# Key and query copies alternate between two engines, and the engines' orders written out as text, in a fused attention and feed-forward kernel

### What does this kernel compute?

```python
def reference(x, Wq, bq, Wk, bk, Wv, bv, Wp, bp, W, b, logits, u):
    a = layernorm(x)
    q, k, v = heads(a @ Wq + bq), heads(a @ Wk + bk), heads(a @ Wv + bv)
    att = einsum('bhtd,bhsd->bhts', q, k) / sqrt(64)
    att = softmax(where(tril * (cols % 4 != 3), att, -inf))
    y = einsum('bhts,bhsd->bhtd', att, v)          # heads joined again
    x = x + layernorm(y @ Wp + bp)
    idx = argmax(log_softmax(logits) + gumbel(u))  # one of 8 weight matrices
    return x + layernorm(layernorm(x) @ W[idx] + b[idx])
```

### What does the change do?

Before, the K and Q products of tiles with n = 0 and 1 were all copied by ScalarE, those of n = 2 alternated (even on ScalarE, odd on VectorE), and those of n = 3 were all copied by VectorE. Now n = 0 stays on ScalarE and n = 1, 2 and 3 alternate. The scheduler with its table of durations is gone: the orders of the five queues stand in the program as strings, one letter for a job with a count behind it, where the jobs of one kind keep their turn. The new strings differ from the scheduler's orders in the place of single jobs. The VectorE copies of the last group but one of value products get an explicit wait for the normalised tokens whose buffer they overwrite. What is allocated and what each job does is otherwise unchanged.

```diff
 def evictor(u):
     if u[0] == "V":
         return "dve"
     n = u[1] // 2 if u[0] == "K" else u[1]
-    if n == 3:
-        return "dve"
-    return "act" if n < 2 or u[2] % 2 == 0 else "dve"
+    return "act" if n == 0 or u[2] % 2 == 0 else "dve"
...
-def make_order():
-
-    jobs, lead, fills, attention = jobs_of()
-    queue, landed = lay_out(jobs, lead, fills, attention)
...
+NAMES = {
+    "pe": {"f": "fill", "q": "qk", "p": "pv", "t": "tailo", "a": "tailf"},
...
+ORDER = {
+    "pe": ("f43qqf7pfqqfppqppqfpqppqpqppqf12qppfpffpffpqf4pqqppffppffppqqpf10pffppqqppfffppqpf4pqppf4pqf4ppqpf4pqf4q"
+           "pqppf4ppf4pqppf4pqf4qppqf4ppqf4pppqfqpppf4qpqfpfffppqqpf4qffpffppqppfppqppqffppqfpfpqfqpfpffppqqppfpfqfp"
...
+           "pfqqfpfppqppqppfqppfqppfqppfppqffqppfqfppqppqppfqppfpqpffqpfqpfppqfpqfpqppqppfppqfpffpqfppfpqffpqppqppfp"
+           "qfpfqppqfppfqppqppfqppfqfppqppqppfqpfpqfppqfppqfpqpfpqpfpqpfqp6t4a4"),
...
+def in_order(engine, turn):
+
+    names, keys = NAMES[engine], {kind: iter(found) for kind, found in turn.items()}
+    text, queue = "".join(ORDER[engine]), []
+    for i, letter in enumerate(text):
+        if letter.isdigit():
+            continue
+        j = i + 1
+        while j < len(text) and text[j].isdigit():
+            j += 1
+        for _ in range(int(text[i + 1:j] or 1)):
+            kind = names[letter]
+            key = next(keys[kind])
+            queue.append((len(queue), *key) if kind == "fill" else (len(queue), kind, key))
+    return queue
+
+
+TURN = keys_in_turn()
+PE_Q, DVE_Q, ACT_Q, POOL_Q, SP_Q = [in_order(e, TURN[e]) for e in ("pe", "dve", "act", "pool", "sp")]
...
         def evict(u):
             ps = pj[bank(UNIT_N[u] - 1)]
+            if u[:2] == ("V", 6):
+                V.wait_ge(s_apply, 40 if u[2] < 2 else 38)
             V.wait_ge(s_unit, UNIT_N[u])
```

More of the change, by code:

```diff
@@ L78, in masked @@
     return parts[0][0] >= 6 * (k // 8)
[L81 to L84, removed]
 def pairs(units):
@@ L164, in slots @@
     return {"P": 16, "N": 1, "C": 1}.get(u[0], 8)
-def step_us(s):
-    return sum(w for _, _, w, _ in STEPS[s][1]) / 512
 def token_tiles():
@@ L224 @@
[L224 to L231, removed]
@@ L232 @@
[L232 to L239, removed]
@@ L242, in jobs_of @@
[L242 to L264, removed]
-        else:
[L266 to L269, removed]
@@ new lines, in evictor, with keys_in_turn, job, after_unit @@
+    return "act" if n == 0 or u[2] % 2 == 0 else "dve"
+LOADS = [("wk", 0, 0), ("wk", 0, 1), ("wk", 1, 0), ("wk", 1, 1), ("wv", 0, 0), ("wv", 0, 1),
+         ("wq", 0, 0), ("wq", 0, 1), ("wv", 1, 0), ("wv", 1, 1), ("wq", 1, 0), ("wq", 1, 1)]
+def keys_in_turn():
+    turn = {e: {} for e in ("pe", "dve", "act", "pool", "sp")}
+    def job(engine, kind, *keys):
+        turn[engine].setdefault(kind, []).extend(keys)
+    def after_unit(u):
+        if u[0] in "KQV":
+            job(evictor(u), "evict", u)
+        elif u[0] == "N":
+            job("dve", "square", u)
+            job("dve", "norm", u)
+            if u[1:] in (("Q", 0, 0), ("Q", 0, 1)):
+                job("dve", "bound", (0, u[3]))
+            if u[1:] in (("K", 3, 1), ("K", 5, 1), ("K", 7, 1)):
+                job("dve", "bound", (u[2] // 2, 2))
+        elif u[0] == "C":
+            job("dve", "cmax", u[1:])
+            job("act", "croot", u[1:])
+            job("dve", "negc", u[1:])
+        else:
+            job("dve", "zadd" if u[0] == "O" else "fadd", u[1:])
@@ L270, in jobs_of @@
     fills = [pieces(singles(second_half() + proj_units(1)) if t == 0 else proj_units(t + 1)) for t in range(3)] + [pieces(post_units())]
     lead = [("turnin", u[1]) if u[0] == "T" else ("unit", (u, 0, slots(u))) for u in lead_units()]
[L272 to L327, removed]
-                if v[1:] in (("K", 3, 1), ("K", 5, 1), ("K", 7, 1)):
-                    job("dve", "bound", (v[2] // 2, 2), ("norm", v))
-            elif v[0] == "C":
-                job("dve", "cmax", v[1:], ("made", v))
-                job("act", "croot", v[1:], ("cmax", v[1:]))
-                job("dve", "negc", v[1:], ("croot", v[1:]))
-            elif v[0] == "O":
-                s = v[1]
-                job("dve", "zadd", v[1:], ("made", v), ("x1", s - 1) if s else None, None if s else ("biases", 0))
-                if v[2]:
-                    job("dve", "zstat", s, ("zadd", v[1:]))
-                    job("pool", "zroot", s, ("zstat", s))
-                    job("dve", "x1", s, ("zroot", s), ("resid", s))
-                    job("dve", "xstat", s, ("x1", s))
-                    job("pool", "x1root", s, ("xstat", s))
-                    job("dve", "ln3", s, ("x1root", s), ("turn", s - 1) if s else None)
-                    job("sp", "turn", s, ("ln3", s), ("made", ("F", s - 2, 1)) if s >= 2 else None)
-            elif v[0] == "F":
-                s = v[1]
-                job("dve", "fadd", v[1:], ("made", v), ("final", s - 1) if s else None, None if s else ("bf", 0))
-                if v[2]:
-                    job("dve", "fstat", s, ("fadd", v[1:]))
-                    job("pool", "froot", s, ("fstat", s))
-                    job("dve", "final", s, ("froot", s))
-                    job("dve", "finish", s, ("final", s))
-                    job("sp", "store", s, ("finish", s))
-                    job("sp", "resid", s + 4, ("store", s))
@@ L355, in jobs_of @@
-    for i in range(2, 12):
-        job("pool", "load", i, ("weight", LOADS[i - 2]), ("load", i - 1) if i > 2 else None)
-    for c in range(8):
-        job("pool", "wp", c, ("made", ("Q", 3, 7)), ("exp", 2 * BASE[2] + 24 + 9 * c))
-    first = 2 * BASE[3]
-    for c in range(8):
-        job("pool", "wf", c, ("made", ("K", 7, 7)), ("exp", first - 32 + 5 * c))
-    job("sp", "bcol", 0, ("made", ("O", 3, 1)), ("bf", 0))
-    job("pool", "biasrow", 0, ("made", ("O", 3, 1)))
-    job("pool", "biasrow", 1, ("bcol", 0), ("biasrow", 0))
@@ L365, in jobs_of @@
-    job("sp", "brow", 0, ("biasrow", 1))
-    job("sp", "biases", 0, ("made", ("V", 7, 2, 1)))
-    for s in range(4):
-        job("sp", "resid", s, ("biases", 0), ("exp", first + 4 + 6 * s))
-    job("pool", "bf", 0, ("made", ("V", 7, 2, 1)), ("exp", first + 30))
-    job("dve", "ones", 0, ("apply", 39))
-    attention = []
-    for s in range(2 * NP):
-        k, parts = STEPS[s]
-        t, hp = k // 8, k % 8
-        new = s == 2 * FIRST[k]
-        opens = new and (hp == 0 or k == 4)
-        half = hp // 4 if t == 0 else 2
-        e = 3 if k == 0 else 7
-        job("pe", "qk", s, ("exp", s - 2) if s >= 2 else None,
-            *((("evict", ("K", 2 * t, e)), ("evict", ("K", 2 * t + 1, e)), ("evict", ("Q", t, e))) if opens else ()))
-        job("act", "exp", s, ("qk", s), ("exp", s - 1) if s else None, ("pv", (s - 4, 1)) if s >= 4 else None,
-            ("negc", (t, half)) if opens else None)
-        if masked(s):
-            job("pool", "mask", s, ("exp", s), ("load", 5), ("mask", s - 1) if s and masked(s - 1) else None)
-        which = (0, 1) if s + 3 < 2 * NP else (2,)
-        job("pe", "pv", (s, which[0]), ("mask" if masked(s) else "exp", s), ("ycopy", k - 1) if new and k else None,
-            ("ycopyb", k - 1) if new and k else None,
-            ("evict", ("V", 2 * t + 1, 2, 1)) if opens and k else None,
-            ("ones", 0) if opens and t == 3 else None,
-            *[("evict", ("V", p[0] // 3, p[0] % 3, 0)) for p in parts if k == 0],
-            *([cleared(i) for i in range(LEAD - 4, LEAD) if bank(i) > 1] if s == 0 else []))
-        if which[1:]:
-            job("pe", "pv", (s, 1), ("pv", (s, 0)))
-        if s < 3:
-            attention.append(("qk", s))
@@ L397, in jobs_of @@
-    for s in range(2 * NP):
-        if s + 3 < 2 * NP:
-            attention += [("pv", (s, 0)), ("qk", s + 3), ("pv", (s, 1))]
-        else:
-            attention.append(("pv", (s, 2)))
-    for k in range(32):
-        last = 2 * LAST[k] + 1
-        summed = ("pv", (last, 1 if last + 3 < 2 * NP else 2))
-        job("dve", "ycopy", k, summed, ("ynorm", (k - 2, 1)) if k >= 2 else None)
-        job("act", "ycopyb", k, summed, ("ynorm", (k - 2, 1)) if k >= 2 else None)
-        by = "sp" if k < 31 else "act"
-        job(by, "zrow", k, ("ycopy", k), ("ycopyb", k))
-        job("dve", "zinv", k, ("zrow", k))
-        job(by, "zout", k, ("zinv", k))
-        job(by, "zback", k, ("zout", k), ("ynorm", (k - 1, 1)) if k else None)
-        for hd in range(2):
-            job("dve", "ynorm", (k, hd), ("zback", k))
@@ L414, in jobs_of @@
-    for kind in IN_TURN:
-        keys = sorted(key for name, key in jobs if name == kind)
-        for before, key in zip(keys, keys[1:]):
-            jobs[kind, key][3].append((kind, before))
-    return jobs, lead, fills, attention
-URGENT = {"ycopy": 3.6, "evict": 2.8, "exp": 0.2, "mask": 12.7, "bound": 5.9, "cmax": 3.0, "croot": 5.2,
-          "negc": -9.1, "zrow": -5.4, "zinv": -0.4, "zout": 17.2, "zback": 9.9, "rstd": 0.5, "final": 2.6,
```

(189 more changed lines are left out.)

26 lines of the change are left out of this document (added), and 3 rows, old and new, of the table NAMES.

### What does the profiler show before the change?

One profiled execution on the slowest core, in us unless ns is written; L12 is line 12 of the kernel. 1 busy time (PEld: TensorE's weight loads), 2 busy tenths in 40 slices (PEclk: granted clock), 3 DMA queues, 4 the chain that ended last, 5 costly groups with the idle time before them and its releaser, 6 DMA issues.

```text
span 725.5 us, 17666 instructions; the slowest of 8 cores (718.7 to 725.5 us)
## 1 busy us (share of the span) xinstructions
PE 656.3 (90%) x5678; PEld 354.1 (49%) x5691; DVE 416.5 (57%) x744; ACT 514.9 (71%) x600; POOL 193.3 (27%) x367
## 2 busy tenths in 40 slices
PE   1599979999899999999999999989999999999956
PEld 1354434445565565455655554544555555555412
DVE  4356567987775443443242323474767767676396
ACT  3344254235678888789989998888789899889146
POOL 1112142334532322211212233341531331322100
PEclk9999999999999999999999999999999999999979
DMA  8999379775461311301122223442242233324314
GB/s 198 157 209 181 84 177 204 186 175 143 108 161 32 87 33 31 61 17 31 35 41 47 46 45 61 103 133 59 94 128 88 59 106 89 89 74 118 102 30 145
DMA packets 82470, 71.91 MB, mean 99 GB/s; under 512 B 61776, under 2 KB 68176, under 8 KB 82384
## 3 DMA queue, kind: packets, MB, share of 16 engines
q1 hardware_dynamic: 73088, 59.38, 31.5%
q0 software_dynamic: 8928, 11.14, 10.2%
q10 hardware_dynamic: 368, 0.27, 0.2%
HBM read 60.66 MB, written 8.52 MB: 95 GB/s over the span
## 4 chain that ended last, share of the span: by engine, by line
PE 61%; ACT 11%; DMA 10%; issue 8%; DVE 7%; POOL 3%; DVEq 0%; ACTq 0%; SPq 0%; POOLq 0%
PE pj L900 20%; PE yab L1026 18%; PE pj L945 11%; ACT Pr L1458 9%; PE sps L968 7%; DMA wkb<-wk 3%; DMA zb<-zscr 2%; POOL Pr L1605 2%; PE yab L945 2%; DMA wvb<-wv 1%; PE sps L970 1%; DMA xq<-xq 1%; PE pj L1077 1%; DMA zr<-yev 1%; PE pj L950 1%
## 5 line engine op out<-in xcount | busy, mean ns | idle before, releaser
L1458 ACT ACTIVATE Pr<-sps,negc 128x1024 bf16<-128x1024 f32 (+1 forms) x416 | 425.6, 1083 | 91.2 <-PE sps L970 86.7
L1026 PE MATMUL yab<-Pr,Vsb 64*65 64x512 bf16 (+3 forms) x1900 | 265.1, 344 | 12.5 <-ACT yev L1465 4.9
L1026 PEld LDWEIGHTS yab<-Pr,Vsb 64*65 64x65 bf16 x1900 | 117.4, 106 | 103.3 <-issue 57.8
L968 PE MATMUL sps<-QY,Ksb 64*128 64x512 bf16 (+2 forms) x480 | 152.9, 340 | 4.6 <-ACT Pr L1458 3.1
L970 PE MATMUL sps<-QY,Ksb 64*128 64x512 bf16 (+2 forms) x480 | 153.9, 342 | 0.0
L1605 POOL TENSOR_TENSOR Pr<-Pr,mk_sb 128x172 bf16<-128x172 bf16 x192 | 105.1, 566 | 169.8 <-ACT Pr L1458 168.9
L1230 DVE TENSOR_TENSOR QY<-yev,zb 64x512 bf16<-64x512 f32 x64 | 45.7, 713 | 43.6 <-DMA zb<-zscr 42.6
L968 PEld LDWEIGHTS sps<-QY,Ksb 64*128 64x128 bf16 x480 | 43.9, 94 | 52.5 <-issue 28.8
L900 PE MATMUL pj<-wpb,QY 64*128 64x512 bf16 x384 | 54.6, 376 | 0.8 <-DVE ff L1285 0.5
L1132 DVE TENSOR_TENSOR Vsb<-pj,bvb 128x512 bf16<-128x512 f32 x44 | 29.1, 686 | 36.6 <-PE pj L900 30.2
L970 PEld LDWEIGHTS sps<-QY,Ksb 64*128 64x128 bf16 x480 | 43.8, 94 | 1.2
(11 more groups left out here) (190 smaller groups left out, 834.8 us busy)
## 6 DMA issues: line engine op xcount, KB each, us to landing
xin<-xkv SPq DMA_DIRECT2D x21, 512.0 KB, 4.5
xr<-xq SPq DMA_DIRECT2D x16, 512.0 KB, 3.6
zb<-zscr SPq DMA_DIRECT2D x31, 256.0 KB, 3.7
xin<-xq SPq DMA_DIRECT2D x12, 512.0 KB, 5.0
out<-xr SPq DMA_DIRECT2D x12, 512.0 KB, 2.7
wkb<-wk POOLq DMA_DIRECT2D x4, 512.0 KB, 12.1
wvb<-wv POOLq DMA_DIRECT2D x4, 512.0 KB, 8.1
wqb<-wq POOLq DMA_DIRECT2D x4, 512.0 KB, 12.2
```

The lines of the kernel that those rows point to most:

```text
L968: PE.matmul(sps[s % 2][:, 0, off:off + w], Ksb[0:64, g, hp, kc:kc + 128], QY[0:64, t, hp, n0:n0 + w], start=True, stop=True, tile_position ...
L1026: mm = PE.matmul(yab[0:65, 512 * hd + n0:512 * hd + n0 + w], Vsb[64 * row:64 * row + 64, c, 65 * h:65 * h + 65], Pr[64 * row:64 * row + 64 ...
L1458: A.activation(out=Pr[:, s % 4, :, 0:wide], in_=sps[s % 2][:, :, 0:wide], func=AF.Exp, bias=negc[:, k:k + 1], scale=0.125).then_inc(s_exp, 1)
```

### How long did it take before?

| | before |
|---|---|
| median of 3 runs | 730.04 us (729.83 to 730.88) |
| profiled execution | 726.94 us, span of its slowest core 725.5 us |
| cores' spans | 718.7 to 725.5 us |
| TensorE busy | 656.3 us (90%) |
| ScalarE busy | 514.9 us (71%) |
| VectorE busy | 416.5 us (57%) |
| GpSimd busy | 193.3 us (27%) |
| chain that ended last | PE 61%, ACT 11%, DMA 10%, issue 8%, DVE 7%, POOL 3% |

### What happened to the run time?

The edit saved 0.66% of the run time.

The changed kernel takes 725.52 us (median of 4 runs, 724.85 to 726.77) against 730.46 us for the kernel before on the same chip: a ratio of 0.9934, 95% interval 0.9917 to 0.9952. The profiled execution took 725.67 us, its slowest core 724.3 us.

A forecast was written before the change was run, and what follows sets the result against it. The prediction took TensorE to bound the kernel where the copies move. About 5.5 us of waits removed, less some 2 us for delayed exponentials, gave 730.0 - 3.5 = 726.5 us, range 720.5 to 731.5.

The forecast's parts named there:

- TensorE bounds the kernel, and a gain comes out of its idle time: Where the copies move, TensorE is busy 53.2 and 53.0 of 55 us; gain only from its few idle microseconds, head or end.
- four waits: TensorE's larger explicit waits, 105 to 655 us: 3.0 + 2.8 + 2.7 + 2.3 = 10.8 us, about 5.5 us removable.
- The copies go to the busier engine and buy a bank that is free 0.6 us earlier: Tiles 2 and 4: 12 copies each change engine, about 7 us; paired copies side by side free both banks 0.6 us earlier.
- The price of exponentials that stand behind a copy on ScalarE: Some 2 us taken back for exponentials behind a copy on ScalarE, which has 5 us idle in 55.
- The strongest way to the other side: Each of 12 copies moved to ScalarE delays exponentials 0.58 us, TensorE lacks other work: 7 us lost, 737 us; slower overall 0.23.
- The head and the end stay as they are: At the kernel's head and end, the diff was said to leave loads and chains as they are; no size given.
- The sum, 5.5 - 2 = 3.5 us: Whole kernel: about 5.5 us of waits removed, some 2 us taken back for delayed exponentials, net 3.5 us, giving 726.5 us.
- The range of 720.5 to 731.5: Whole-kernel time range around the 726.5 us forecast; chances 0.63 faster, 0.14 within 0.2%, 0.23 slower.
- That the new orders matter more than the copies: Between 105 and 655 us, moving single jobs was to take about 5.5 us off TensorE's waits, mattering more than the copies.

### Why the prediction came out right, and what it missed

The main cause of the measured gain (730.46 to 725.52 us) is that TensorE waits less during the attention (17.3 us idle in the second to fourth tile before, 10.6 after), through the new order and the alternating copies together, and the gain is small because misplaced jobs at the end give most of it back. By medians of the cores the second, third and fourth tile became 3.1, 4.5 and 3.2 us shorter, together 10.8, and the time from the last exponential to the end 11.1 us longer, 63.8 instead of 52.7.

The two causes were separated in kernels with plain transfers in place of the 46 transposing ones. There the start and the four tiles took 672.0 us in the kernel before, 658.9 with the new orders and the copies on their old engines, and 655.6 with the copies alternating too; the end took 52.7, 63.4 and 63.4 us. So the new orders won 13.1 us and lost 10.7 again, and the copies won 3.3. The three kernels took 728.2, 727.4 and 725.6 us: the orders won the most by far, but of what is left the copies' part is the larger, as far as times that scatter by some microseconds from run to run can tell.

The start and the first tile together became 1.9 us shorter by medians (84.2 + 113.0 against 79.0 + 120.1) and 6.1 in the pair with plain transfers (84.1 + 111.6 against 81.3 + 120.5). They vary by some microseconds from core to core, and the new order does some of their work before the first exponential or in the second tile instead, so how much of the net 4.9 us belongs to them stays open within those bounds.

Point by point:

- **TensorE bounds the kernel, and a gain comes out of its idle time.** Right. Between 325 and 380 us it went from 53.0 to 54.2 us busy of 55. TensorE's idle time in the four tiles fell from 7.2, 4.6, 5.0 and 7.7 us to 6.7, 2.4, 1.5 and 6.7 (medians of the cores). That is 6.7 of the 10.8 us won from the second tile on; the rest must lie in starts of matmuls that follow closer on one another, which the modelled ends count as busy: the fourth tile has as many weight loads as before, within 2 of 2561, and became 3.2 us shorter with 1.0 us less idle time. Of four waits that the prediction added up to 10.8 us (masks, output copies on two engines, query copies on VectorE), 3.8 us were left. It had left out one of the same size, 2.8 us in 15 short waits of score products for an exponential, of which 0.3 us were left.
- **The copies go to the busier engine and buy a bank that is free 0.6 us earlier.** Right as far as the waits show it, and it depends on the order around it. With the new orders and the copies put back on their old engines, the third tile's attention took 147.9 us instead of 144.1, and no other stage changed by more than 0.6 us; 2.3 us of it are TensorE's waits for query and key copies on VectorE, each at most 0.6 us, which are gone when the copies alternate. With the old orders and the copies alternating, the kernel took 740.1 us against 728.2: TensorE's waits for copies on VectorE between 80 and 225 us grew from 2.7 to 8.6 us.
- **The price of exponentials that stand behind a copy on ScalarE, put at 2 us.** Not seen. In the new orders the copies brought 3.8 us net in the tile where ScalarE got them, while ScalarE was busy 52.8 us of 55; a price inside that net was not measured by itself. The strongest way to the other side, 737 us through copies on ScalarE that delay the exponentials, is matched in size by what the exchange alone gave in the old orders (740.1 us), but not in place: only 2.3 us of that loss sat in the third tile, where ScalarE got the copies, and 8.0 us in the first, where VectorE got them.
- **The head and the end stay as they are.** Wrong, and the main miss: the end was taken as unchanged. All five queues were written anew. In the changed kernel TensorE stood still for 9.40 us between the last weighted sum and the last rows' projection, where the kernel before went on at once. It waited for the second normalisation of the last but one pair of heads, which VectorE's queue held behind a feed-forward result, whose root GpSimd's queue held behind the last masks. With that normalisation moved ahead the kernel took 719.5 us instead of 725.6, with the root moved too 717.3 (plain transfers in all three).
- **The sum, 5.5 - 2 = 3.5 us.** Near the measured 4.9 us by luck: two larger sizes offset each other, a gain of 11 us from the second tile on, twice the 5.5 us of the sum, and 11 us lost at the end, for which the sum had no term. The range of 720.5 to 731.5 held for the same reason. That the new orders matter more than the copies is right for what they won and, as far as these times can tell, wrong for what was left of it.

The loss at the end is accounted for in the traces. From the end of the last weighted sum to the end of the last projection it took 27.6 us (662.2 to 689.8) against 16.2 (674.7 to 691.0). Of the 11.4 us more, 9.4 are the wait. After it TensorE ran at a lower clock. These are TensorE's stretches (busy us, clock, DMA share, GB/s), of the changed kernel:

```profile
662.00:671.50 9.50, 0.18 (x3) 0.74 0.04 2
671.50:677.60 6.10, 6.01 (x17) 0.57 0.79 224
677.60:690.00 12.40, 12.23 (x57) 1.00 0.43 124
```

and of the kernel before, right after its last weighted sum:

```profile
674.50:687.00 12.50, 12.21 (x57) 1.00 0.33 106
```

After 9.4 us without work the granted clock was 0.57, close to the lower of the two levels (1.2 and 2.4 GHz). The first 16 products took 6.0 us (671.59 to 677.58); at 216 ns apiece, as in the kernel before, they take 3.5. That is 2.5 us, against which the kernel before waited 0.5 us for its last normalisation: 9.4 + 2.5 - 0.5 = 11.4.

The Trainium skill gives start-to-start times for matmuls of 512 columns, 426.7 ns cold and 215.7 ns warm ("TensorE: Matmul & The Clock Gate", section "Wait — 56ns, not 53.3ns?"). The trace agrees: in the chain of work that ended last, seven of them take 2.99 us (427 ns each) after the pause and seven 1.51 us (216 ns each) later (start us, us, what):

```profile
672.17 2.99 PE pj L802 x7
...
677.96 1.51 PE sps L802 x7
```

VectorE did nothing for 9.31 us in front of the feed-forward result that waited for GpSimd's root. For the last 3.6 us of them a copy whose feed-forward product TensorE had finished at 659.0 us stood ready behind the blocked job. The Trainium skill says that the queues of ScalarE, VectorE and GpSimd are strict FIFO ("PSUM — Partial Sum Buffer", section "Engine vs sequencer instructions"), and this trace agrees.

The standing explains only a part of the late normalisation. Its factors came by a transfer that landed at 661.5 us, 1.0 us before VectorE went on, where in the kernel before they had landed 12 to 13 us before the last weighted sum ended. After that VectorE worked off the jobs in front of it until 670.5 us. This fits what moving the jobs gave: with the normalisation moved ahead the time from the last exponential to the end was 4.2 us shorter, with the root moved too a further 1.9. Why the factors came so much later is open.

Which single moves in the new orders won the 3 us each in the second and fourth tile was not isolated. The order itself shows one systematic difference: fill pieces that stand directly behind a weighted sum number 47, 72 and 120 in the second, third and fourth tile, where they were 32, 46 and 95, and fewer weighted sums follow one another (49, 90 and 121 instead of 61, 113 and 150). That this carries the gain is argued, not shown.

### What carries over to other kernels?

Split a difference by stage before explaining it: here 11 us won and 11 us lost looked like one small gain, and the larger cause of what was won is not the larger cause of what was left. When orders of in-order queues are searched, follow the one job that the last stage waits for back through every queue it passes; a job that stands behind one that waits for a third engine can cost as much as a slow job. Moving work between engines and ordering it belong together: the same exchange of copies was worth 3.8 us in one order and cost 12 us in the other.

### What did the runs show of the hardware that was not expected?

A short pause went with a lower clock. With both jobs moved, TensorE stood 3.1 us, the granted clock fell to the lower of its two levels in the pause or right after it on all eight cores, and the next 16 products took 4.9 to 6.4 us. In the kernel before, where TensorE went on at once, the clock was at the upper level through the same products on all eight cores, and they took 3.5 us. So the wait cost more than its length. The rows are of the slowest core, where the 16 products took 5.8 us (662.85 to 668.62) at a granted clock of 0.59:

```profile
659.70:662.80 3.10, 0.02 (x1) 0.67 0.07 3
662.80:668.60 5.80, 5.75 (x16) 0.59 0.10 11
668.60:681.00 12.40, 12.27 (x57) 1.00 0.68 229
```
